# A two-layer kernel with recurrence and routed experts: four recurrences interleaved with the expert slots through one PSUM bank, second load of sorted rows in two pieces, query and key projections in three rounded parts

**Profiler page.** How to read it: one execution, slowest core, us unless ns; L and a number is a source line. 1 busy time by engine, 2 the same in 40 slices (tenths; PEclk the granted TensorE clock), 3 DMA queues, 4 the chain that set the end, 5 groups by cost and what they waited for, 6 DMA issues and landing times.

```text
span 399.3 us, 6279 instructions
## 1 busy us (share of the span) xinstructions
PE 378.4 (95%) x1853; PEld 280.9 (70%) x1853; DVE 268.7 (67%) x755; ACT 224.4 (56%) x447; POOL 219.8 (55%) x214
## 2 busy tenths in 40 slices
PE   6979898979999998999999999999999999999995
PEld 5766346968888887877667677667677676776772
DVE  5987995524333645439679689599598697766573
ACT  3494995435455577778584574564654744823321
POOL 4437777655533352456737638539449268268352
PEclk9677999989999999999999999999999999999999
DMA  8998311520003000060440410600601501404100
GB/s 236 237 307 320 109 47 50 156 80 21 26 22 107 21 20 21 20 233 28 181 138 1 171 70 0 240 0 1 240 0 30 211 0 43 197 0 164 77 26 27
DMA packets 26400, 38.70 MB, mean 97 GB/s; under 512 B 2640, under 2 KB 22608, under 8 KB 23936
## 3 DMA queue, kind: packets, MB, share of 16 engines
q1 hardware_dynamic: 24224, 33.87, 26.1%
q0 software_dynamic: 2144, 4.44, 3.3%
HBM read 29.22 MB, written 9.08 MB: 96 GB/s over the span
## 4 chain that ended last, share of the span: by engine, by line
PE 66%; DVE 16%; ACT 7%; DMA 5%; issue 4%; POOL 1%; POOLq 0%; DVEq 0%; ACTq 0%
PE ps L967 11%; PE ps L958 6%; PE ps L957 6%; PE ps L956 6%; PE ps L858 6%; PE ps L838 4%; PE ps L840 3%; PE ps L839 3%; PE ps L868 3%; PE ps L942 3%; DMA sorted_sb<-sorted_rows 3%; PE ps L779 2%; PE ps L895 2%; PE ps L763 2%; DVE score L1394 2%
## 5 line engine op out<-in xcount | busy, mean ns | idle before, releaser
L440 POOL TENSOR_TENSOR gu<-gu 128x512 f32<-128x512 f32 x64 | 84.0, 1318 | 86.7 <-DVE gu L1470 81.5
L956 PE MATMUL ps<-xc_round,w_round 128*128 128x512 f32 x144 | 82.8, 575 | 0.6 <-DVE gu L1458 0.5
L654 ACT ACTIVATE gu<-gu 128x512 f32<-128x512 f32 x64 | 40.3, 630 | 75.3 <-DVE gu L1470 75.2
L967 PE MATMUL ps<-gu,w2s 128*128 128x512 f32 x144 | 73.5, 593 | 0.5 <-POOL gu L440 0.5
L404 POOL DMA_INDIRECT home_y<-sorted_sb,home x35 | 34.1, 973 | 55.9 <-ACT sorted_sb L581 51.6
L958 PE MATMUL ps<-xc_round,w_rest 128*128 128x512 f32 x144 | 56.9, 395 | 0.0
L957 PE MATMUL ps<-xc_rest,w_round 128*128 128x512 f32 x144 | 56.6, 393 | 0.0
L1470 DVE TENSOR_TENSOR gu<-ps,w_raw 128x512 f32<-128x512 f32 x64 | 43.7, 686 | 19.1 <-PE ps L958 18.4
L1320 DVE TENSOR_TENSOR sx_rest<-ps,sx_round 128x128 fp32r<-128x128 f32 x35 | 10.2, 291 | 56.4 <-ACT sx_round L567 56.4
L576 ACT COPY h0T<-ps 128x512 f32<-128x512 f32 x35 | 20.6, 587 | 43.6 <-PE ps L868 43.5
L394 POOL DMA_INDIRECT sorted_rows<-sorted_sb,slot x32 | 34.6, 1082 | 16.5 <-issue 8.8
(11 more groups left out here) (202 smaller groups left out, 762.0 us busy)
## 6 DMA issues: line engine op xcount, KB each, us to landing
w_raw<-score_rows SPq DMA_DIRECT2D x8, 1024.0 KB, 5.6
sorted_sb<-score_rows SPq DMA_DIRECT2D x4, 1024.0 KB, 4.7
w0d<-score_rows SPq DMA_DIRECT2D x4, 1024.0 KB, 6.9
sorted_rows<-zero_rows SPq DMA_DIRECT2D x1, 2358.0 KB, 17.2
xa<-in_x SPq DMA_DIRECT2D x8, 256.0 KB, 4.7
w_raw<-in_gate_up SPq DMA_DIRECT2D x1, 2048.0 KB, 15.2
xnT<-home_y SPq DMA_DIRECT2D x8, 256.0 KB, 7.5
out_x<-xa SPq DMA_DIRECT2D x7, 256.0 KB, 2.4
```

The lines of the kernel that those rows point to most:

```text
L440: pool.tensor_tensor(gu[:, e % RING, 1, :], gu[:, e % RING, 0, :], gu[:, e % RING, 1, :], ALU.mult).then_inc(s["m_h"], 1)
L654: nc.scalar.activation(gu[:, e % RING, 0, :], gu[:, e % RING, 0, :], ACT.Silu).then_inc(s["m_sg"], 1)
L956: pe.matmul(bank, w13_round[:, c], xc_round[par][:, :], start=True, stop=False)
L967: pe.matmul(ps[:, 3, :], w2s[:, w * P:(w + 1) * P], gu[:, e % RING, 1, :], start=(e == 0), stop=(e == E1)).then_inc(s["m_y"], 1)
```

**Starting point.**

| | before |
|---|---|
| median of 3 runs | 399.21 us |
| profiled execution | 401.31 us, span 399.3 us |
| TensorE matmul busy | 378.4 us, 95% |
| VectorE busy | 268.7 us, 67% |
| ScalarE busy | 224.4 us, 56% |
| GpSimd busy | 219.8 us, 55% |
| chain that ended last | PE 66%, DVE 16%, ACT 7%, DMA 5%, issue 4% |
| mean granted TensorE clock | 0.974 of full speed |

**Reference program.**

```python
# layer 0
xn = layernorm(x)
x_scan = sigmoid(xn @ Wg.T + bg) * tanh(xn @ Wv.T + bv)
a = 0.001 + 0.998 * sigmoid(xn @ Wd.T + bd)
s = scan(h = a_t * h + x_t)                  # per sequence, over its 512 tokens
# 4 groups of 2 experts, hidden 256; each token uses the 2 experts of its best group
y = einsum('te,tef,efd->td', w, silu(xn @ gate_w) * (xn @ up_w), down_w)
x = x + s * silu(y)
# layer 1
xn = layernorm(x)
q = elu(xn @ Wq.T + bq) + 1;  k = elu(xn @ Wk.T + bk) + 1;  v = xn @ Wv.T + bv
s = causal_linear_attention(q, k, v) @ Wo.T + bo   # per 256 tokens
# 8 experts (the 2 best scores of a token count) and one shared expert, hidden 128
y = shared(xn) + sum_e score_e * ((silu(xn @ w1[e]) * (xn @ w3[e])) @ w2[e])
x = x + s * silu(y)
```

**Modification.** Recurrences 4 to 7 are taken out of the stage ahead of the slots. Each is spread over four slots: three projections one after the other through bank 5 with a tanh after each, and in the fourth the transposes. The splitting of `w13` starts at slot 18 in place of 2. The load of the second part's rows is issued as 3 tiles and then 23. On VectorE the token numbers come from a GpSimd iota, `homes()` is gone, and the order ahead of the slots changes. In layer 1, the queries and keys of sequences 2 to 7 are computed as three fp32r matmuls; for these sequences the rounding reads PSUM and stands ahead of the copy `xn1T_out`, the rest moves from GpSimd to VectorE, and a third pair of buffers is added.

```diff
-LATE = 2
-TURN_AFTER = (2, 4)
+LATE = 4
+EARLY = SEQS - LATE
+VISITS = 4
-REC_BANKS = (SEQS - LATE) * (6,) + LATE * (5,)
+REC_BANKS = EARLY * (6,) + LATE * (5,)
+SOON = FULL + 3
-SPLIT_AT = 2
+SPLIT_AT = VISITS * LATE + 2
...
-            for h, n in enumerate((slice(0, FULL), slice(FULL, SORTED))):
-                sp.wait_ge(scattered[h], 16 * PT[h])
+            for h, n in enumerate((slice(0, FULL), slice(FULL, SOON), slice(SOON, SORTED))):
+                if h < PARTS:
+                    sp.wait_ge(scattered[h], 16 * PT[h])
                 sp.dma_start(sorted_sb[:, n, :], rows_t[:, n, :]).then_inc(sorted_in[h], 16)
...
+            def late_tanh(q, i):
+                par = q % 2
+                act.wait_ge(s["late_mm"], 3 * (q - EARLY) + i + 1)
+                if i == 0:
+                    act.wait_ge(s["rec_scan"], q - 1)
+                    nc.scalar.activation(td[:, par, :], ps[:, 5, :], ACT.Tanh, bias=a0bh[:, 2:3],
+                                         scale=0.5).then_inc(s["rec_keep"], 1)
+                    act.wait_ge(s["rec_keep"], 2 * q + 1)
+                    nc.scalar.activation(td[:, par, :], td[:, par, :], ACT.Identity, bias=half[:, 0:1],
+                                         scale=0.499).then_inc(s["rec_keep"], 1)
+                if i == 1:
+                    nc.scalar.activation(tg[:, par, :], ps[:, 5, :], ACT.Tanh, bias=a0bh[:, 0:1],
+                                         scale=0.5).then_inc(s["rec_gate"], 1)
+                if i == 2:
+                    nc.scalar.activation(tv[:, par, :], ps[:, 5, :], ACT.Tanh, bias=a0b[:, 1:2]).then_inc(s["rec_act"], 1)
...
+            def late_project(q, i):
+                if i == 0:
+                    pe.wait_ge(s["rec_act"], EARLY)
+                    pe.wait_ge(s["rec_out"], q)
+                if i == 1:
+                    pe.wait_ge(s["rec_keep"], 2 * q + 1)
+                if i == 2:
+                    pe.wait_ge(s["rec_gate"], q - EARLY + 1)
+                c = (2, 0, 1)[i]
+                pe.matmul(ps[:, 5, :], a0w[:, c * P:(c + 1) * P],
+                          xnT[:, q * SEQ:(q + 1) * SEQ], start=True, stop=True).then_inc(s["late_mm"], 1)
...
                 late_slot(n)
-                for i in range(LATE):
-                    if n == TURN_AFTER[i]:
-                        rec_turn(SEQS - LATE + i)
+                if n < VISITS * LATE:
+                    q, i = EARLY + n // VISITS, n % VISITS
+                    if i < 3:
+                        late_project(q, i)
+                    else:
+                        rec_turn(q)
...
             slots(1)
-            groups_of_tiles(FULL, SORTED, steps[0:1, :], step_by[:, :])
-            for q in range(2, SEQS - LATE):
+            rest_of_w0(0)
+            rest_of_w0(1)
+            rec_value(2)
+            rec_scan(2)
+            rest_of_w0(2)
+            dve.wait_ge(s["fused"], 1)
+            nc.vector.tensor_copy(vg_w[:, 0:P], ps[:, 7, 0:P])
+            nc.vector.tensor_copy(bv_wo[:, :], ps[:, 7, P:2 * P]).then_inc(s["fused_out"], 1)
+            rest_of_w0(3)
+            for q in range(3, EARLY):
                 rec_value(q)
                 rec_scan(q)
-                if q - 2 < GROUPS:
-                    rest_of_w0(q - 2)
...
+            groups_of_tiles(FULL, SORTED, steps[0:1, :], step_by[:, :])
...
+            def projected(k, i, bank):
+                w = slice(i * P, (i + 1) * P)
+                pe.wait_ge(s["c_rest"], k + 1)
+                pe.wait_ge(s["qk_split"], 1)
+                pe.matmul(ps[:, bank, :], qk_round[:, w], xc_round[k % XCS], start=True, stop=False)
+                pe.matmul(ps[:, bank, :], qk_round[:, w], xc_rest[k % XCS], start=False, stop=False)
+                pe.matmul(ps[:, bank, :], qk_rest[:, w], xc_round[k % XCS], start=False,
+                          stop=True).then_inc(s[("c_q", "c_k")[i]], 1)
...
                         if u == 14:
+                            round_of(k + 1, 6)
                             xn1T_out(k + 1, 6)
-                        if u == 16:
+                        if u == 17:
                             relu(k + 1, 0, 6)
-                        if u == 17:
-                            relu(k + 1, 1, 5)
+                    if u == 0 and 0 < j < SEQS - 1:
+                        relu(k, 1, 5)
...
-                        if u == 15:
-                            query(k + 1, 6)
                         if u == 16:
-                            key(k + 1, 5)
+                            projected(k + 1, 0, 6)
+                        if u == 17:
+                            projected(k + 1, 1, 5)
...
                         if u == 15:
+                            rest_of(k + 1, 6)
                             values_out(k + 1, 0, 4)
```

More of the change, by code:

```diff
@@ L72 @@
 ATT_EPS = 1e-6
-MAGIC = float(1 << 23)
+MAGIC = float(3 << 22)
 C_ID, C_LOWER, C_CAUSAL, C_ONES = (i * P for i in range(4))
@@ L121, in gated_recurrent_moe_two_layers @@
         w2s = sb("w2s", [P, (E1 + 1) * P])
+        qk_round = sb("qk_round", [P, 2 * P], F32R)
+        qk_rest = sb("qk_rest", [P, 2 * P], F32R)
         vg_w = sb("vg_w", [P, P + E1])
@@ L138, in gated_recurrent_moe_two_layers @@
         home_f = sb("home_f", [P, SORTED])
+        token_no = sb("token_no", [P, SORTED])
         away = sb("away", [P, SORTED])
-        place_no = sb("place_no", [P, 1])
+        token_i = sb("token_i", [P, SORTED], I32)
         group = sb("group", [1, SORTED], I32)
@@ L173, in gated_recurrent_moe_two_layers @@
         group_f = sb("group_f", [1, SORTED])
-        past = sb("past", [P, SORTED, STEPS])
+        past = sb("past", [1, SORTED, STEPS])
         usum = sb("usum", [P, most, GROUPS])
@@ L230, in in_one_place @@
             return old + (new[:-1] if short > 0 else new)
+        HALF_E = E1 // 2 * SEQ
+        sorted_sb, spread0, xc2_round, xc2_rest = in_one_place(
+            [[("sorted_sb", [P, ROWS_AT + TILES, ROW], F32)]],
+            [("spread0", [P, HALF_E], F32), ("xc2_round", [P, SEQ], F32R), ("xc2_rest", [P, SEQ], F32R)])
+        rows = sorted_sb[:, ROWS_AT:ROWS_AT + TILES, :]
         w0_raw, w0_rest = in_one_place([[("w0_raw", [P, GROUPS * 2 * GU0], F32)]], [("w0_rest", [P, GROUPS * 2 * GU0], F32R)])
@@ L237, in gated_recurrent_moe_two_layers @@
             [[("sg0", [P, 2, 512], F32)]], [("xc1_round", [P, SEQ], F32R), ("xc1_rest", [P, SEQ], F32R)])
-        xc_round, xc_rest = (xc0_round, xc1_round), (xc0_rest, xc1_rest)
+        xc_round = (xc0_round[:, :], xc1_round[:, :], xc2_round[:, :])
+        xc_rest = (xc0_rest[:, :], xc1_rest[:, :], xc2_rest[:, :])
+        XCS = len(xc_round)
         td, scan, w13_round, of = in_one_place(
@@ L258, in gated_recurrent_moe_two_layers @@
         x_in = [sem(f"x_in{q}") for q in range(SEQS)]
-        sorted_in = [sem(f"sorted_in{h}") for h in range(PARTS)]
+        sorted_in = [sem(f"sorted_in{h}") for h in range(PARTS + 1)]
         y_home = [sem(f"y_home{h}") for h in range(PARTS)]
@@ L376, in _ @@
             pool.memset(step_by[:, GROUPS - 1:2 * GROUPS:GROUPS], float(D0 * (1 - GROUPS))).then_inc(s["pool_const"], 1)
+            pool.iota(token_i[:, :], pattern=[[P, SORTED]], base=1, channel_multiplier=1).then_inc(s["numbered"], 1)
+            pool.wait_ge(s["numbered"], 1)
+            pool.tensor_copy(token_no[:, :], token_i[:, :]).then_inc(s["numbered"], 1)
+            pool.wait_ge(s["numbered"], 2)
+            pool.tensor_copy(rows[:, :, P + EPG], token_no[:, 0:TILES]).then_inc(s["numbered"], 1)
             for q in range(SEQS):
@@ L384, in _ @@
                 pool.tensor_tensor(nmr[:, part], nmr[:, part], rstd[:, part], ALU.mult).then_inc(s["rstds"], 1)
+            pool.wait_ge(s["numbered"], 3)
             pool.wait_ge(s["zeroed"], 16)
@@ L426, in rest_of @@
                 pool.wait_ge(s["c_round"], k + 1)
-                wait(pool, "m_gu", SLOTS * (k - 1))
-                pool.tensor_tensor(xc_rest[k % 2][:, :], xn1T[:, :], xc_round[k % 2][:, :].bitcast(F32),
+                pool.tensor_tensor(xc_rest[k], xn1T[:, :], xc_round[k].bitcast(F32),
                                    ALU.subtract).then_inc(s["c_rest"], 1)
@@ L467, in _ @@
                 hidden1(j, 2)
-                if j + 1 < SEQS:
-                    rest_of(j + 1)
+                if j == 0:
+                    rest_of(1)
                 hidden1(j, 3)
@@ L560, in _ @@
             round_w0(3)
-            for q in range(4, SEQS - 1):
+            for q in range(4, EARLY):
                 rec_tanh(q)
                 rec_out(q - 2)
+            rec_out(EARLY - 2)
             def sxT_out(n, par):
@@ L610, in xn1T_out, with round_of, round_qk @@
                 nc.scalar.copy(xn1T[:, :], ps[:, bank, :]).then_inc(s["c_xT"], 1)
[L612 to L615, removed]
+            def round_of(k, bank):
+                act.wait_ge(s["c_turned" if bank else "c_xT"], k + 1)
+                wait(act, "m_gu", SLOTS * (k - 2))
+                if k == XCS - 1:
```

(68 more changed lines are left out.)

7 lines of the change are left out of this document (2 added, 5 removed).

**Estimate beforehand.** The prediction took TensorE to set the time in both places. It added about 5 us in the slots, 5 for the wait for ya and 1.7 in layer 1 to 399.2 us, giving 411 us, range 402 to 418.

**After the run.** The kernel now needs 4.9% more time.

The changed kernel takes 418.7 us (median of 10 runs, 415.93 to 422.66) against 399.01 us for the kernel before (median of 10 runs, 396.52 to 400.44): a ratio of 1.0487, with a 95% interval of 1.0445 to 1.0529. It is slower by 4.9%. The ratio compares fast runs alone and leaves out two slow ones of the kernel after (422.57 and 422.66 us). The profiled executions have spans of 417.9 and 399.3 us; 18.6 us lie between them.

The account below looks back on a forecast made before the run.

Parts of the forecast that it names:

- all three places: Slots, sending tiles home and layer 1: forecast to add about 5, 5 and 1.7 us.
- The step that failed: Layer 1: six roundings of about 0.6 us ahead cost +3.6, cheaper projections give -1.9; net about +1.7 us.
- The slots: Slots up to slot 16: added projections and scan waits against a closed hole and earlier start; net about 5 us later.
- 12 projections at 0.86 us: Slots: four recurrences bring 12 f32 projections, 0.86 us each from start to start, 10.3 us in all.
- the closed hole: Slots: TensorE's 2.06 us wait at 84.68 for the second part's rows goes, with its half-speed restart; about 3.7 us saved.
- the earlier start: Ahead of the slots: VectorE has two recurrences fewer ahead, so slots start some 2.5 us earlier.
- transposes that wait for a scan: Slots: turns of the late recurrences that wait for a scan may add 1 to 2 us.
- The way home: GpSimd's sending home starts after slot 15; ya comes 27 to 30 us later, blocking ScalarE and TensorE about 5 us.
- the rounded projections: Layer 1: twelve projections fall from 0.86 to three times 0.23 us, -1.9 us.
- the rounding that now stands ahead of the copy of `xn1T`: Layer 1: a rounding of about 0.6 us delays the copy TensorE already waits for, six times: +3.6 us.
- The way to the other side: Slots begin well before 55 us, projections fill TensorE's holes, ya comes in time: about 394 us; faster by over 1%: 0.09.

**Why the prediction was wrong.**

The forecast was 411 us (402 to 418), clearly slower; measured were 418.7, just beyond the range. It named all three places, but forecast 5 + 5 + 1.7 us for them where 5.7 + 6.5 + 6.3 were measured. The step that failed is layer 1's: a wait of TensorE for ScalarE that the same diff makes, about 1 us a sequence, was put at nothing. Behind the other two numbers the mechanism was in part another than forecast as well, and that they came out near is in part luck. Below, a slot is the work on one sorted tile, numbered like it; a tile's mark is the start of its rounding on ScalarE; `gf` is the silu that closes a sequence of layer 1; and the period is the time from one `gf` to the next.

**What makes the kernel slower.** There is no single cause. Of the 18.6 us between the two profiled spans, 5.7 stand at tile 17, 6.5 come between tiles 24 and 34, and 6.3 in layer 1. Each was tested: with the layer 1 part undone alone the kernel took 413.52 us and layer 1's period was again 28.21 us; with GpSimd's wait for the recurrences moved behind its first 19 tiles it took 413.5 us and 4.8 of the 6.5 us were back; with two recurrences in the slots in place of four, and the splitting of the layer 1 weights from slot 10 on, the 6.5 us went whole and the kernel took 411.39 us. The 5.7 us are the balance of the terms in the next paragraph, the largest of them the 12 projections that TensorE now does in full slots.

**The slots: forecast 5 us later, measured 5.7, by terms that were off and made up for each other.** The prediction put 12 projections at 0.86 us into the slots (10.3 us), took back 3.7 us for the closed hole and 2.5 us for the earlier start, and allowed 1 to 2 us for transposes that wait for a scan. Slot 0 in fact starts 5.0 us earlier (53.54 against 58.50), twice the forecast, though in three other kernels with the same code up to there it started at 53.85 to 55.84, and TensorE never waited for a scan in the slots. In their place came a term that the prediction lacked: with four recurrences fewer to project, TensorE has two holes of 4.67 and 4.29 us while VectorE finishes the splits, a scan and the groups of the second part's tiles, and its granted clock falls to 0.50, the 1.2 GHz level, until after 62 us. That costs 3.8 us in the profiled execution: with 19 matmuls of zeros in the two holes and nothing else changed, the clock stayed at 1.00, the way from slot 0's first gate matmul to tile 3 fell from 11.96 to 8.12 us, and the kernel took 415.35 us. Against the kernel with ScalarE's order of layer 1 changed, whose slots are the same and in whose execution the low clock ended earlier (9.82 us), it is 1.7. From slot 0's gate to tile 17 these terms give 10.3 + 3.8 - 3.7 = 10.4 us, and 10.7 were measured (62.58 against 51.89). That they meet so closely is in part chance, since smaller terms are left out: two more sets of transposes, some 0.4 us each, stand in the slots now, and a wait of 1.64 us in slot 1 of the kernel before is gone, with 0.55 in its place. The projections' own share was tested by cutting them to 64 of 512 columns: 6.6 us went, where seven eighths of 10.3 would be 9.0. The transposes then waited 1.5 us for scans; the other 0.9 was not found.

The Trainium skill (TensorE: Matmul & The Clock Gate, What's actually happening) has it that "the default state is throttled, and activity releases the throttle." The trace agrees: the clock was down after the holes and came back in the first busy slots, and filling the holes kept it up. The Trainium skill, in another section of TensorE: Matmul & The Clock Gate (Wait — 56ns, not 53.3ns?), gives 426.7 ns from start to start for 512 columns at the lower level and 215.7 at the upper. In slot 0 at the lower level the rounded 512-column matmuls start 0.43 us apart; at the upper level they start 0.23 us apart, slightly above the page's figure.

**The way home: forecast 5 us, measured 6.5, by another wait than the one forecast.** The prediction read from the code that GpSimd's first indirect DMA home waits for the last recurrence's transposes, which now come after slot 15, and worked out that 16 tiles at 1.26 us and a load of 5 to 7.5 us make ScalarE wait 5 us for `ya`. The start was as read: 115.17 us, after 44.93 us of idleness, against 74.44 before. But that wait was only 0.93 us: the loads took 5.0 us in the median, not the 7.5 us that the row of before showed, and `ya` was there 24.1 us after the first tile went home (115.17 to 139.27). The sixteenth went at 134.11, so landing and load together took 5.2 us, where 7 to 9.5 were forecast. What ended the stage was the next thing in GpSimd's queue: the scales of sequence 0 (the factors of its layernorm) stand behind the rest of the backlog and six splits of layer 1 weights, and came at 151.95 where the kernel before had them at 141.32. ScalarE waited 3.51 us for them, TensorE 3.18, and the granted clock fell to 0.64 in the stretch from 154 to 158 us after that hole. What was missed is that the queue has a second consumer behind the first. That 5 us were forecast and 6.5 measured is thus no proof of the forecast step.

**Layer 1: forecast +1.7 us, measured +6.3.** This is the failed step. The prediction took -1.9 us for the rounded projections and +3.6 for the rounding that now stands ahead of the copy of `xn1T`. The rounding was right: the value projections, which need that copy, start 0.49 us later against TensorE's last matmul (0.73 us gap, 0.24 before), six times. The projections save by difference about 0.43 us a sequence, also near the forecast of 0.32. What was left out is the other line of the same diff: the key's relu moved from the end of one sequence to the head of the next. It looks free, since ScalarE is busy only 54% of the time (56% before). But there ScalarE has a string of instructions without a gap, two table loads of 1.28 us among them, up to the silu `gf` that frees the accumulation bank. Before, `gf` ended at 265.03 and TensorE needed it at 265.22; there was 0.2 us of room, and 1.28 us (274.18 to 275.46 in the kernel after) was put ahead of it. TensorE's gap for it is 1.02 us. 0.49 + 1.02 - 0.43 = 1.08 us a sequence, and the period went from 28.22 to 29.30 us; the 0.43 is what makes this sum close. A second run bears it out: with both orders swapped (the copy ahead of the rounding, `gf` ahead of the silu of `ya`) and the three rounded parts kept, the copy's gap was back at 0.25 us, that for `gf` was 0.50, and 28.22 + 0.50 - 0.43 = 28.29 us, where a period of 28.28 us was measured; the kernel took 413.32 us. No run puts the relus back alone, so their share of the wait is read from the timeline.

**The way to the other side**, slots that begin before 55 us, did come true as far as its first condition (53.54 us) and gained little: the 12 projections don't fall into TensorE's holes, which lie ahead of slot 0, but behind them, into slots that were already full.

**What to carry to other kernels.**

Work moved from a stage that waits for another engine into a stage that TensorE fills is paid there nearly in full, and the hole that it leaves costs again if the clock falls in it. Moving half the work didn't halve the loss here: 3.9 of 5.7 us stayed.

When a wait at the head of an in-order queue moves later, follow everything behind it in that queue, not only the first consumer. Here the engine waited 0.93 us for the first and 3.51 us for the second.

A share of busy time says nothing about room at one place. Before putting an instruction into a string on an engine that is half idle, read from the timeline when the string's last result is ready and when it is needed: 0.2 us of room was all there was.

**What the hardware showed that was not expected.**

- With two holes of 4.67 and 4.29 us on TensorE, and little but 1.1 us of transposes between them, the granted clock was 0.98 from 42 to 46 us and 0.50 from 46 to 62 us, also in the stretches in which it was busy for 3.53 and 3.92 of 4 us. After a single hole of 3.18 us it was 0.64 in the next 4 us stretch and 0.94 in the one after. In the kernel before, holes of 0.85 and 1.64 us around 58 to 62 us left it at 1.00.
- A 256 KB load whose median from issue to landing was 7.5 us in one execution took 5.0 us in the other with the same size and queue. Why was not looked into.
- GpSimd's indirect DMAs in a row start 1.26 us apart (0.96 us each and 0.30 between them), whichever tile they send; 16 of them are 20 us. The distance was 1.25 to 1.27 us in every run in which a backlog was sent.
- A VectorE instruction of 128x4 elements (the negated mean of layer 1) took 0.17 us where no GpSimd instruction ran beside it, and 1.11 to 1.14 us in five sequences of the kernels before and after each, where it started within a GpSimd product of 128x512 elements; it then ended 0.01 to 0.03 us after that product. No run separates the cause.
